# Loads in order of need, split feed-forward weights and a new order of steps in a two-layer attention kernel

**Profile.** One profiled execution on the slowest core, in us unless ns is written; L12 is line 12 of the kernel. 1 busy time (PEld: TensorE's weight loads), 2 busy tenths in 40 slices (PEclk: granted clock), 3 DMA queues, 4 the chain that ended last, 5 costly groups with the idle time before them and its releaser, 6 DMA issues.

```text
span 146.0 us, 2848 instructions; the slowest of 8 cores (138.3 to 146.0 us)
## 1 busy us (share of the span) xinstructions
PE 127.6 (87%) x1000; PEld 112.0 (77%) x1000; DVE 83.7 (57%) x327; ACT 63.1 (43%) x183; POOL 40.3 (28%) x57
## 2 busy tenths in 40 slices
PE   7929999999099996979999999999999979998721
PEld 7829888887068975767999999999998858886300
DVE  6612395698399894667014124623602598879792
ACT  3012508899399744021200601015448276798100
POOL 8599963950000077050001400130000111001010
PEclk9996999999969999999999999999999999999965
DMA  4991264599997357970000000000000000000002
GB/s 136 200 346 48 108 144 146 150 279 278 355 340 307 110 100 198 379 263 3 4 2 0 2 0 4 0 0 0 4 0 0 0 0 4 0 4 4 0 0 72
DMA packets 7306, 14.57 MB, mean 100 GB/s; under 512 B 1564, under 2 KB 3868, under 8 KB 7292
## 3 DMA queue, kind: packets, MB, share of 16 engines
q1 hardware_dynamic: 4540, 6.00, 14.5%
q0 software_dynamic: 1776, 6.95, 14.4%
q10 hardware_dynamic: 976, 1.44, 3.1%
HBM read 11.24 MB, written 2.87 MB: 97 GB/s over the span
## 4 chain that ended last, share of the span: by engine, by line
PE 69%; DVE 11%; issue 8%; DMA 6%; ACT 3%; POOL 1%; SPq 1%; DVEq 0%; ACTq 0%
PE PS L850 36%; PE PS L928 14%; DMA w_mem<-in_pack_q 6%; PE PS L958 5%; PE PS L1042 5%; PE PS L978 3%; ACT rel L573 3%; DVE sm L698 2%; PE PS L896 1%; PE PS L878 1%; PE PS L995 1%; DVE st L623 1%; DVE w L779 1%; PE PS L1022 1%; DVE wt L708 1%
## 5 line engine op out<-in xcount | busy, mean ns | idle before, releaser
L573 ACT ACTIVATE rel<-sm,mx 128x256 f32<-128x256 f32 (+1 forms) x48 | 24.5, 549 | 10.6 <-DVE mx L698 10.0
L437 POOL TENSOR_TENSOR rs<-rs,minus_half 128x1 f32<-128x1 f32 x10 | 5.9, 595 | 69.9 <-DVE rs L626 69.8
L928 PE MATMUL PS<-k,q 128*128 128x256 f32 x64 | 16.7, 404 | 3.8 <-DVE mx L698 3.8
L698 DVE CUSTOM_DVE_ANT_0 sm<-PS,rel 128x256 f32<-128x256 f32 x32 | 17.9, 612 | 2.4 <-issue 2.3
L928 PEld LDWEIGHTS PS<-k,q 128*128 128x128 f32 x64 | 12.2, 201 | 6.4 <-DVE mx L698 4.9
L850 PE MATMUL PS<-w,w_mem 128*128 128x128 f32 x128 | 15.8, 278 | 0.0
L850 PE MATMUL PS<-rel,w_mem 128*128 128x128 f32 x128 | 15.6, 278 | 0.0
L850 PEld LDWEIGHTS PS<-rel,w_mem 128*128 128x128 f32 x128 | 14.9, 192 | 0.3
L850 PEld LDWEIGHTS PS<-w,w_mem 128*128 128x128 f32 x128 | 14.9, 192 | 0.2
L698 DVE CUSTOM_DVE_ANT_0 sm<-PS,mask_add 128x256 f32<-128x256 f32 (+1 forms) x32 | 10.0, 353 | 7.5 <-issue 7.0
L530 ACT ACTIVATE wt<-PS 128x512 f32<-128x512 f32 (+1 forms) x19 | 9.4, 521 | 10.0 <-PE PS L958 10.0
(11 more groups left out here) (164 smaller groups left out, 223.3 us busy)
## 6 DMA issues: line engine op xcount, KB each, us to landing
w_mem<-in_w POOLq DMA_DIRECT2D x4, 1024.0 KB, 15.4
rel<-e_scr SPq DMA_DIRECT2D x8, 158.0 KB, 4.0
wf_mem<-in_wf POOLq DMA_DIRECT2D x1, 1024.0 KB, 9.0
e_scr<-band ACTq DMA_DIRECT2D x2, 384.0 KB, 3.1
band<-w_scr SPq DMA_DIRECT2D x2, 384.0 KB, 4.5
late_mem<-in_late POOLq DMA_DIRECT2D x1, 768.0 KB, 11.2
w_scr<-w SPq DMA_DIRECT2D x4, 158.0 KB, 8.4
w_scr<-rel SPq DMA_DIRECT2D x4, 158.0 KB, 4.7
```

The lines of the kernel that those rows point to most:

```text
L437: Gp.tensor_tensor(rs[:, n:n + 1], rs[:, n:n + 1], minus_half[:, :], ALU.pow).then_inc(rs_ready, 1)
L573: ins = A.activation(dst, sm[:, n % S_RING, i, 0:nk], ACT.Exp, bias=mx[:, a, h:h + 1], scale=-1.0, accum_out=sums[:, a, h:h + 1])
L698: ins = V.tensor_tensor_reduce(out=sm[:, n % S_RING, i, 0:nk], in0=bank(n % S_RING)[:, i * S:i * S + nk], in1=added, scale=1.0, scalar=3.0 ...
L928: ins = TE.matmul(bank(n % S_RING)[:, i * S:i * S + nk], q, k, start=True, stop=True)
```

**Old kernel.**

- time, median of 3 (lowest to highest): 147.97 us (147.22 to 149.89)
- profiled execution: time; span of the slowest core (core 2): 147.75 us; 146.0 us
- spans of cores 0 to 7: 145.4, 138.3, 146.0, 140.6, 145.5, 141.2, 143.9, 139.6 us
- busy on core 2: PE, PEld, DVE, ACT, POOL: 87%, 77%, 57%, 43%, 28%
- DMA: bytes, mean rate over the span: 14.57 MB, 100 GB/s
- median from issue to landing: w_scr<-w, w_scr<-rel, band<-w_scr: 8.4, 4.7, 4.5 us
- TensorE busy on core 2 in 36.4 to 51.4 us, and on core 1: 11.22 us, 13.39 us of 15.00

**Task.**

```python
def _L0_xattn_ref(query, key, value, ...):        # 16 heads, clipped relative positions (+-16)
    logits = einsum('bhqd,bhkd->bhqk', q, k) + einsum('bhqd,qkd->bhqk', q, rel_k)
    w = softmax(logits)
    x = einsum('bhqk,bhkd->bhqd', w, v) + einsum('bhqk,qkd->bhqd', w, rel_v)
    return merge_heads(x) @ Wo.T + bo

def _L0_ffn_ref(x, ...):                          # E = 4 experts, I = 1024
    expert_idx = argmax(x @ W_router)
    h = gelu(einsum('th,ehi->tei', x, W1) + b1)   # W1: (4, 256, 1024)
    intermediate = einsum('te,tei->ti', one_hot(expert_idx), h)
    return layer_norm(intermediate @ Wo + bo + x) * gamma + beta

def _L1_xattn_ref(query, key, value, mask, ...):  # 16 heads, causal and masked
    scores = where(causal | mask, -inf, q @ k.T / sqrt(16))
    return merge_heads(softmax(scores) @ v) @ Wout.T + b_out

def _L1_ffn_ref(x, weight):                       # ternary weights, activations rounded to 8 bits
    ...

x = x + _L0_xattn_ref(_layernorm(x), ctx, ctx, ...)
x = x + _L0_ffn_ref(_layernorm(x), ...)
x = x + _L1_xattn_ref(_layernorm(x), ctx, ctx, mask, ...)
x = x + _L1_ffn_ref(_layernorm(x), weight)
```

**Change tried.** The set-up loads of c (context) and k (key weights) move from ScalarE's queue into SyncE's behind q. The last three set-up packs are put in another order, and the second zeroing of scratch comes ahead of them. Each expert's w1 (1 MB each) is loaded in two halves of its columns: the first four half-loads where the whole ones were, the second four once band 0 has landed; wf and the second part of late now wait for band 1. GpSimd's work on the mask and on XB moves ahead of the wait for band 0. The up products wait for the half that they read. The order of steps is another: values1 moves up, the unload, inverse and band_T steps of tile 0 move ahead of scores 14, and all the up products stand before scores 16.

```diff
 ORDER_TABLE = """
-    values0 0
-    scores 0, keys1 0
+    keys1 0
+    scores 0, values0 0
     scores 1
     scores 2
     scores 3, probs_T 0
...
-    scores 9
-    scores 10
-    scores 11, inverse 0
-    scores 12, probs_T 4, sums 1
-    scores 13, probs_T 5, weigh 0
+    scores 9, values1 0
+    scores 10, inverse 0, sums 1, probs_T 4
+    scores 11, probs_T 5
+    scores 12, weigh 0, unload 0, probs_T 6, probs_T 7
+    scores 13, inverse 1, probs_T 8, weigh 1, probs_T 9, band_T 0, unload 1, b1 0
     scores 14
-    scores 15, probs_T 6, probs_T 7, values1 0, inverse 1, unload 0, probs_T 8, weigh 1, band_T 0
-    probs_T 9, sums 2, probs_T 10, sums 3, unload 1, rel_v 0, probs_T 11, out0 0, ffn_stats 0
-    inverse 2, unload 2, weigh 2, probs_T 12, ffn_in 0, probs_T 13, router 0, probs_T 14, probs_T 15
-    b1 0, experts 0, weigh 3, inverse 3, up 0, band_T 1, unload 3, up 1, rel_v 1
-    up 2, out0 1, up 3, ffn_stats 1, up 4, ffn_in 1, up 5, router 1, up 6
-    up 7, experts 1, down 0, down 1, up 8, gelu 0, gelu 1, up 9, ffn_out 0
-    up 10, l1_stats 0, l1_in 0, up 11, l1_q 0, up 12, gelu 2
+    scores 15, sums 2, rel_v 0, probs_T 10, probs_T 11, out0 0, ffn_stats 0, weigh 2, inverse 2
+    probs_T 12, ffn_in 0, sums 3, unload 2, probs_T 13, router 0, probs_T 14, probs_T 15, experts 0
+    weigh 3, inverse 3, unload 3, up 0, up 1, band_T 1, up 2, gelu 0, rel_v 1
+    up 3, out0 1, up 4, ffn_stats 1, up 5, ffn_in 1, up 6, router 1, up 7
+    experts 1, gelu 1, down 0, down 1, up 8, up 9, up 10, gelu 2, ffn_out 0
+    l1_stats 0, l1_in 0, up 11, up 12, down 2, up 13, gelu 3, l1_q 0, up 14
+    up 15
     scores 16
-    scores 17, up 13, up 14, up 15, gelu 3
-    scores 18, down 2, down 3, probs_T 16, ffn_out 1, probs_T 17
...
@@ SyncE
             sp.dma_start(const_mem[:, :], consts).then_inc(const_loaded, 16)
-            load_pack("q")
+            for n in ("q", "c", "k"):
+                load_pack(n)
...
             zero_scratch(0)
-            load_pack("w")
             zero_scratch(1)
-            for n in ("r", "v"):
+            for n in ("w", "v", "r"):
                 load_pack(n)
@@ GpSimd
-            def load_expert(e):
-                pool.dma_start(w1[:, e, :, :], w1_in[e].rearrange("(c p) i -> p c i", p=P)).then_inc(w1_loaded, 16)
+            def load_expert(e, half):
+                at = slice(half * I // 2, (half + 1) * I // 2)
+                pool.dma_start(w1[:, e, :, at], w1_in[e][:, at].rearrange("(c p) i -> p c i", p=P)).then_inc(w1_loaded[half], 16)
...
             pool.wait_ge(rel_loaded[0], 16 * RG)
             for e in range(E - 1):
-                load_expert(e)
-            pool.dma_start(late_mem[:, 0:LATE_FIRST], late[:, 0:LATE_FIRST]).then_inc(late_loaded[0], 16)
-            pool.dma_start(rows[:, 0, :], rows_in[0:D].partition_broadcast(P)).then_inc(rows_loaded[0], 16)
+                load_expert(e, 0)
...
-            load_expert(E - 1)
+            load_expert(E - 1, 0)
+            pool.dma_start(late_mem[:, 0:LATE_FIRST], late[:, 0:LATE_FIRST]).then_inc(late_loaded[0], 16)
+            pool.dma_start(rows[:, 0, :], rows_in[0:D].partition_broadcast(P)).then_inc(rows_loaded[0], 16)
...
-            pool.wait_ge(band_loaded[0], 16)
-            pool.wait_ge(v0_psum, 1)
-            pool.wait_ge(k1_psum, 1)
-            pool.wait_ge(v1_psum, 1)
-            pool.dma_start(wf, wf_in.rearrange("(i p) d -> p i d", p=P)).then_inc(wf_loaded, 16)
-            pool.dma_start(rows[:, 1:, :].rearrange("p r d -> p (r d)"), rows_in[D:].partition_broadcast(P)).then_inc(rows_loaded[1], 16)
-            pool.dma_start(late_mem[:, LATE_FIRST:], late[:, LATE_FIRST:]).then_inc(late_loaded[1], 16)
...
+            pool.wait_ge(band_loaded[0], 16)
+            for e in range(E):
+                load_expert(e, 1)
+            pool.dma_start(rows[:, 1:, :].rearrange("p r d -> p (r d)"), rows_in[D:].partition_broadcast(P)).then_inc(rows_loaded[1], 16)
...
+                elif step == "rel_v" and t == 1:
+                    pool.wait_ge(band_loaded[1], 16)
+                    pool.wait_ge(v0_psum, 1)
+                    pool.wait_ge(k1_psum, 1)
+                    pool.wait_ge(v1_psum, 1)
+                    pool.dma_start(wf, wf_in.rearrange("(i p) d -> p i d", p=P)).then_inc(wf_loaded, 16)
+                    pool.dma_start(late_mem[:, LATE_FIRST:], late[:, LATE_FIRST:]).then_inc(late_loaded[1], 16)
@@ ScalarE
             act.dma_start(X[:, 1, :], tile(x, 1)).then_inc(x_loaded[1], 16)
-            for n in ("k", "c"):
-                act.dma_start(pack_at[n], packs[n]).then_inc(pack_loaded[n], 16)
@@ TensorE, step up
-                        pe.wait_ge(w1_loaded, 16 * E)
+                    if i % (IC // 2) == 0:
+                        pe.wait_ge(w1_loaded[i // (IC // 2)], 16 * E)
```

More of the change, by code:

```diff
@@ L112 @@
     scores 3, probs_T 0
-    scores 4
-    scores 5, probs_T 1
+    scores 4, probs_T 1
+    scores 5
     scores 6
@@ L128 @@
-    up 2, out0 1, up 3, ffn_stats 1, up 4, ffn_in 1, up 5, router 1, up 6
-    up 7, experts 1, down 0, down 1, up 8, gelu 0, gelu 1, up 9, ffn_out 0
-    up 10, l1_stats 0, l1_in 0, up 11, l1_q 0, up 12, gelu 2
-    scores 16
-    scores 17, up 13, up 14, up 15, gelu 3
-    scores 18, down 2, down 3, probs_T 16, ffn_out 1, probs_T 17
-    scores 19
-    scores 20, probs_T 18, l1_stats 1
-    scores 21, probs_T 19
+    scores 9, values1 0
+    scores 10, inverse 0, sums 1, probs_T 4
+    scores 11, probs_T 5
@@ L137 @@
+    experts 1, gelu 1, down 0, down 1, up 8, up 9, up 10, gelu 2, ffn_out 0
+    l1_stats 0, l1_in 0, up 11, up 12, down 2, up 13, gelu 3, l1_q 0, up 14
+    up 15
+    scores 16
+    scores 17
+    scores 18
+    scores 19, down 3, ffn_out 1, probs_T 16, probs_T 17
+    scores 20, l1_stats 1, probs_T 18, probs_T 19
+    scores 21
     scores 22, weigh 4, l1_in 1, sums 4
-    scores 23, inverse 4, probs_T 20, l1_q 1, unload 4, probs_T 21, probs_T 22
-    scores 24, sums 5, probs_T 23
+    scores 23, inverse 4, probs_T 20, l1_q 1, probs_T 21, probs_T 22, sums 5, probs_T 23, unload 4
@@ L140 @@
+    scores 24
     scores 25
[L141 to L148, removed]
+    scores 26
+    scores 27, inverse 5, weigh 5, probs_T 24, probs_T 25, unload 5
@@ L149 @@
+    scores 28
+    scores 29, sums 6
+    scores 30, probs_T 26, probs_T 27
+    scores 31, out1 0, inverse 6, probs_T 28, unload 6, weigh 6, probs_T 29, probs_T 30, probs_T 31
+    sums 7, x3_stats 0, inverse 7, weigh 7, unload 7, quantise 0, out1 1, x3_stats 1, bit 0
+    quantise 1, bit 1, finish 0, finish 1
 """
@@ L327, in _program @@
         b1_ready, b1_zeroed, b1_split, oh_zeroed = sem("b1_ready"), sem("b1_zeroed"), sem("b1_split"), sem("oh_zeroed")
-        b1_loaded, mask_loaded, w1_loaded, wf_loaded = sem("b1_loaded"), sem("mask_loaded"), sem("w1_loaded"), sem("wf_loaded")
+        b1_loaded, mask_loaded, wf_loaded = sem("b1_loaded"), sem("mask_loaded"), sem("wf_loaded")
+        w1_loaded = [sem(f"w1_loaded{half}") for half in range(2)]
         scr_zeroed, stored = [sem(f"scr_zeroed{t}") for t in range(T)], sem("stored")
@@ L490, in _ @@
                     pool.wait_ge(b1_split, 2 * i + 2)
-            pool.wait_ge(band_loaded[0], 16)
-            pool.wait_ge(v0_psum, 1)
-            pool.wait_ge(k1_psum, 1)
-            pool.wait_ge(v1_psum, 1)
-            pool.dma_start(wf, wf_in.rearrange("(i p) d -> p i d", p=P)).then_inc(wf_loaded, 16)
-            pool.dma_start(rows[:, 1:, :].rearrange("p r d -> p (r d)"), rows_in[D:].partition_broadcast(P)).then_inc(rows_loaded[1], 16)
-            pool.dma_start(late_mem[:, LATE_FIRST:], late[:, LATE_FIRST:]).then_inc(late_loaded[1], 16)
-            pool.wait_ge(rows_loaded[0], 16)
-            pool.wait_ge(xn_ready, T)
-            Gp.tensor_tensor(XB[:, :, :], X[:, :, :], rows[:, BO0:BO0 + 1, :].broadcast_to([P, T, D]), ALU.add).then_inc(xb_ready, 1)
             pool.wait_ge(mask_loaded, 16 * T)
@@ L507, in _ @@
                                  base=TILE[u] * P, pattern=[[-1, S]], channel_multiplier=1).then_inc(mask_ready, 1)
+            pool.wait_ge(rows_loaded[0], 16)
+            pool.wait_ge(xn_ready, T)
+            Gp.tensor_tensor(XB[:, :, :], X[:, :, :], rows[:, BO0:BO0 + 1, :].broadcast_to([P, T, D]), ALU.add).then_inc(xb_ready, 1)
+            pool.wait_ge(band_loaded[0], 16)
+            for e in range(E):
+                load_expert(e, 1)
+            pool.dma_start(rows[:, 1:, :].rearrange("p r d -> p (r d)"), rows_in[D:].partition_broadcast(P)).then_inc(rows_loaded[1], 16)
             def add_row(dst, src, row, t):
```

**Outcome.** The edit saved 4.4% of the run time.

The kernel takes 142.39 us (median of 4 runs, 141.47 to 144.14) against 148.93 us of the kernel before beside it: a ratio of 0.9564, 95% interval 0.9473 to 0.9654. That is 6.5 us less; 140.6 had been forecast. The ratios leave out executions in which one half of the chip was disturbed, and so do the rows that are compared; the medians are of all executions.

What follows compares the result with a forecast made beforehand. TensorE was taken to bound the kernel, held up three times by transfers in its first 70 us. Gains of 2.4, 2.5 and about 3 us sum to 7.9: 148.0 - 7.9 + 0.5 gives 140.6 us, range 137.0 to 144.5.

Steps and rivals of the forecast that it cites:

- The query product can start 2.4 us earlier: Start of the slowest core: with key weights and context out of the query weights' way, start at about 7.8 instead of 10.2.
- The wait for the window, 2.5 us, goes because 2 MB leave its way: Ninth score pair: TensorE's 2.52 us wait for the second relative window should go once 2 MB of feed-forward weights are postponed.
- The band lands 5 us earlier: First tile's band, delayed by the skewed write of the probabilities: it should land some 5 us earlier.
- The new order covers about 3 us more of TensorE's idle time: First tile's serial chain: band transposes before the last two scores cover part of it, about 3 us of TensorE's idle time.
- the strongest way against the forecast: Band transposes before scores 14: a band still taking 11 us stalls TensorE some 4 us; second-band collision 2 more; about 146.5.
- About 0.5 us of new waiting: Allowance for new waits, about 0.5 us, for postponed weights and for the key weights, now third in one queue.
- Nothing changes behind the up products: After the up products: little changed, and the new order there put at nothing.
- The slowest core reaches its up products 7.65 us behind the quickest, and that is delay: Cross-check: long run of up products begins at 63.10 on the quick core, 70.75 on the slow; 7.65 us is delay.

**Why the prediction was right, and where its steps failed.**

The forecast was 140.6 us with 137.0 to 144.5, and the kernel took 142.39 against 148.93 us.

The main cause of the gain is that two paths which meet at the transposes of the first tile's band were both shortened, by two different parts of the change. One is TensorE's own path: the query weights, the second window, and the half clock that followed the waits for them on the slow cores. The other is the band's: write of the probabilities, load of the band. Before, both were late on the slow cores (on the slowest the band landed at 51.6 us and TensorE came to it at 53.5), so that shortening one uncovered the other. The new set-up queue alone took 2.7% off the time (ratio 0.9732) and left TensorE waiting 2.6 to 3.7 us for the band on cores 0 to 3; postponing 2 MB of feed-forward weights alone took off 1.1%, not clear of noise (0.9893, interval 0.9762 to 1.0023), and had the band's load issued 8.5 us before TensorE came to it on its slowest core. Both together, with the old order of steps, took off 5.0% (0.9505): the whole gain and no less. That this is more than the 3.8% of the two apart lies within the intervals; that each uncovered the other's wait is in the traces.

- "The query product can start 2.4 us earlier": right in size, and on the slowest core it was worth 3.0 us at the first scores (23.2 to 20.2), 1.6 on the mean of the cores. What the step lacked was the clock: the 16 products of the query took 3.69 us at a granted clock of 0.54 on the slowest core of before, and 2.05 on the quickest one at full clock. It isn't a fixed price of the wait (a core of before that waited 2.6 us ran them at full clock), and one core of the kernel after still ran them at 0.54.
- "The wait for the window, 2.5 us, goes because 2 MB leave its way": it went, but the 2 MB were not enough for it. With the 2 MB postponed, and of the rest of the change GpSimd's part alone, TensorE still waited 1.8 to 2.8 us for it on five of eight cores. Each of the other two parts did it. With the new queue alone and all 4 MB loading early, TensorE waited at most 0.8 us for scores on any core. With the 2 MB postponed and the new order, but the old queue, it didn't wait for the window on any core, with products of the values to do in that place. The queue lets the windows be issued ahead of the first weight (15.4 to 23.4 us against 24.3, where they had run from 18.6 to 27.8 across it). That this order of issue is what frees the window is read from the traces; it wasn't tried by itself, and overlap alone doesn't make the wait, since three cores of before had the overlap and no long wait. The term was also too small: TensorE stood 3.8 us, then ran 3 us at 0.51 of its clock.
- "The band lands 5 us earlier": right. Its load is issued 5.7 us earlier on the slowest core (48.4 to 42.7) and 5.3 on the mean. Here the postponement does what it was credited with: with the change's order and queue but the 2 MB loading early, TensorE waits 4.9 to 7.4 us for the band and the kernel takes 146.36 us, 0.9926 of before.
- "The new order covers about 3 us more of TensorE's idle time": this is the step that failed. With the old order and all the loads of the change the kernel took 140.2 us (0.9505), against 142.39 (0.9564) with the new one. Between the transposes and the first up product TensorE had been idle 2.4 us on the slowest core of before; with the old order and the new loads it was idle 1.2 us there on every core, with the new order 1.1, so that the loads had taken away most of what the order was to cover. In its place the order puts the transposes ahead of the last two pairs of scores, where the band of the slowest cores isn't there yet: TensorE stood 3.0 us, which was the strongest way against the forecast, at three quarters of the 4 us given for it, and then ran 4.2 us at 0.60. On the three cores that hardly waited for the band the order did bring 2 to 3 us (spans of 134.8 to 135.1 us, against 137.0 to 138.1 on all cores with the old one, one profiled execution each), but the forecast is of the slowest core. The place of the transposes isn't all of it: with them alone put back behind the last scores the kernel took 143.14 us, with waits of 1.9 us for VectorE's mask and 1.0 for ScalarE's copy. And the order's worth hangs on the rest. With the postponed halves and the old queue it was a gain (146.02 us without it, 143.3 with it). With the new queue and no postponed halves it was probably a loss: 0.9732 without it, 0.9926 with it, intervals that don't overlap, though the second kernel also had GpSimd's later loads moved.
- "About 0.5 us of new waiting": TensorE waited 0.7 us on the slowest core for GpSimd's copy of the key weights and never for a postponed weight. On two other cores it waited 1.5 and 1.6 us for the second tile's band, which it did not do before.
- "Nothing changes behind the up products": right to 0.2 us (54.4 and 54.6).
- "The slowest core reaches its up products 7.65 us behind the quickest, and that is delay": at the first up product it was 7.6 us behind before and still 5.9 after (62.7 against 56.8), so only part of the delay went.

That the sum came out near is in part luck. It was made of waits alone, 7.9 us of them. On the slowest cores TensorE's idle time up to the first up product fell by only 3.4 us (10.2 to 6.9); another 2.3 us came off its busy time (127.6 to 125.3 us over the whole execution), mostly, by the mean granted clock (0.956 before, 0.970 after), products that no longer ran at half clock, which no term had counted.

**What to carry to other kernels.**

Where two late paths meet, price each part of a change by what the other path would still allow, and look at every core: a slow and a quick core of the same program showed here which waits were delay. Behind a long wait of TensorE look for a stretch at half clock, and take its cost from the rows by windows: it may be there or not for the same wait. When a step's input comes through memory, leave TensorE work ahead of the step until the input has landed on the slowest core too; a step moved ahead to "cover" a chain helped the cores where the transfer was early (135 us against 137 to 138) and stalled TensorE, which takes its steps in the table's order, where it was late.

**What the runs showed of the hardware.**

On the slowest core of before the 16 products behind a wait of 3.0 us for the query weights took 3.69 us at a granted clock of 0.54, 1.6 us more than the 2.05 at full clock; a wait of 3.8 us was followed by 3 us at 0.51. But the wait's length doesn't settle it: 2.63 us on another core was followed by full clock, and 0.83 us on a core of the kernel after by 0.54.

The skewed write of the probabilities landed in a median of 7.0 to 8.3 us on the eight cores with all 4 MB of weights loading early, and in 3.2 to 5.4 us with 2 MB of them postponed, in the same order of steps and with the same queue.

With the old order and the change's loads the eight cores ended within 1.1 us of one another, against 7.7 us before. In that execution no core had a wait over 1.2 us for a window or a band, nor a stretch at half clock ahead of the last microseconds, which fits that most of the spread between the cores was these waits and the clock behind them.
